# A transformer tower on one core: the all-lags correlation of the last mixing stage replaced by a bound from the odd frequencies

### Which function is being tuned?

```python
def _L1_attn_ref(x):                     # x is the layernormed state h
    B, C, L = x.shape
    xh = x[:, None]
    f = jnp.fft.rfft(xh, axis=-1)
    corr = jnp.fft.irfft(f * jnp.conj(f), n=L, axis=-1)
    top_k = int(FACTOR * math.log(L))
    weights, delay = jax.lax.top_k(corr, top_k)
    tmp_corr = jax.nn.softmax(weights, axis=-1)
    ...
    pattern = jnp.take_along_axis(xh[:, :, :, None, :], idx, axis=-1)
    delays_agg = jnp.sum(pattern * tmp_corr[..., None], axis=-2)
    return delays_agg[:, 0]

def _L1_ffn_ref(x, W_base, b_base, enc0, enc1, coefs0, coefs1, mask0, mask1):
    base = jnp.einsum('bsd,od->bso', x, W_base) + b_base
    e0 = jnp.einsum('bsd,rd->bsr', x, enc0)
    e1 = jnp.einsum('bsd,rd->bsr', x, enc1)
    ...
    decoded = jnp.einsum('bsr,eor->ebso', e0, w0) + jnp.einsum('bsr,eor->ebso', e1, w1)
    transformed = real_fourier_orthogonal_multiply(decoded)
    return base + transformed.sum(axis=0) * SCALING

h = h + _L1_attn_ref(_layernorm(h, axis=-1))
h = h + _L1_ffn_ref(_layernorm(h, axis=-1), ...)
```

### What was edited?

The lag stage no longer forms the correlation at all lags. It takes the difference of the two halves of each raw row, which holds the odd frequencies alone, folds it, transforms it, squares, adds and transforms back to 256 lags of the odd part. Per row it keeps the odd part at lag 0 and its extremes over the other lags. Their difference, times the row's 1/variance, bounds from below how far every lag's correlation lies under that of lag 0. `shift_phase` compares the least bound with 120; above it nothing more is done, else the general branch now first computes the full correlation, lag by lag. `W_base` is handed over transposed, so a weight block is one matmul of the adapters plus an addition on VectorE instead of eight matmuls; ScalarE and GpSimd split it. The stages run one tile to a slot, 18 slots in all. Lines that go are shown where they are short; the functions removed are those printed above.

```diff
-def correlation_phase(nc, d, cst, HO, vals, idxs, means, rstds, coef, whi, wlo):
+def lag_phase(nc, d, cst, HO, stats, bound, means, rstds, coef, whi, wlo):
...
+        BASES = {2 + k: k for k in range(KC)}
+        BLOCKS = {10 + j: (2 * j, 2 * j + 1) for j in range(KC)}
...
+                def load_wt(u):
+                    kc, half = divmod(u, 2)
+                    sp.dma_start(wt[:, u % 4, :], d["L1_ffn_W_base"][kc * P:(kc + 1) * P, half * 512:half * 512 + 512]).then_inc(d_wt[u % 4], 16)
...
+                for k in range(4):
...
+                def add_squares(t):
+                    pool.wait_ge(s_sq, t + 1)
+                    wait(pool, s_inv, t, 1, -1)
+                    G.tensor_tensor(power[:, t % 2, :, :], sq[:, t % 2, :, 0, :], sq[:, t % 2, :, 1, :], ALU.add).then_inc(s_pw, 1)
+                def low_block(u):
+                    pool.wait_ge(s_whi, u + 1)
+                    G.tensor_tensor(block_of(wlo, u), we[:, u % 2, :], block_of(whi, u).bitcast(F32), ALU.subtract).then_inc(s_wlo, 1)
+                def deviations():
+                    pool.wait_ge(s_mv, C)
+                    G.tensor_tensor(var[:, :], stats[:, :, 1], eps[:, :].to_broadcast([P, C]), ALU.add).then_inc(s_rs, 1)
+                    pool.wait_ge(s_rs, 1)
+                    G.tensor_tensor(rstds[:, :], var[:, :], nhalf[:, :].to_broadcast([P, C]), ALU.pow)
+                    G.tensor_copy(means[:, :], stats[:, :, 0])
+                for t in range(C + 2):
+                    if 1 <= t <= C:
+                        add_squares(t - 1)
+                    if t == 1:
+                        coefficients()
+                    if t == C + 1:
+                        deviations()
+                    for u in BLOCKS.get(t, ()):
+                        low_block(u)
+                def differences(t):
+                    V.tensor_tensor(z[:, t % 2, 0:K1], h3[:, t, 0:K1], h3[:, t, K1:L], ALU.subtract).then_inc(s_z, 1)
+                def statistics(t):
+                    for half in range(2):
+                        last = V.bn_stats(st[:, t % 2, half, :], h3[:, t, half * 512:half * 512 + 512])
+                    last.then_inc(s_ln, 1)
+                def fold_tile(t):
+                    dve.wait_ge(s_z, t + 1)
+                    wait(dve, s_t, t, 1, -1)
+                    V.tensor_copy(nop[:, 0:1], eps[:, :])
+                    V.tensor_tensor(fold[:, t % 2, 0, :], z[:, t % 2, 0:K2], z[:, t % 2, K1:K2:-1], ALU.subtract)
+                    V.tensor_tensor(fold[:, t % 2, 1, :], z[:, t % 2, 1:K2 + 1], z[:, t % 2, K1 - 1:K2 - 1:-1], ALU.add).then_inc(s_fold, 1)
+                def aggregate(t):
+                    dve.wait_ge(s_ln, t + 1)
                     V.tensor_copy(nop[:, 1:2], eps[:, :])
+                    V.bn_aggr(stats[:, t, :], st[:, t % 2, :, :]).then_inc(s_mv, 1)
+                def extremes(t):
+                    dve.wait_ge(s_inv, t + 1)
+                    V.tensor_reduce(bound[:, 0, t:t + 1], ps[:, B_I + t % 2, 1:K2], AX.X, ALU.max)
+                    V.tensor_reduce(bound[:, 1, t:t + 1], ps[:, B_I + t % 2, 1:K2], AX.X, ALU.min)
+                    V.tensor_copy(bound[:, 2, t:t + 1], ps[:, B_I + t % 2, 0:1]).then_inc(s_red, 1)
+                def add_block(u):
+                    if u < 4:
+                        dve.wait_ge(d_wt[u], 16)
+                    else:
+                        dve.wait_ge(d_wt[u % 4], 16 * (u // 4 + 1))
+                    dve.wait_ge(s_wm, u + 1)
+                    if u >= 2:
+                        dve.wait_ge(s_wlo, u - 1)
+                    V.tensor_tensor(we[:, u % 2, :], ps[:, B_W + u % 2, :], wt[:, u % 4, :], ALU.add).then_inc(s_we, 1)
+                V.memset(z[:, :, K1:K1 + 1], 0.0)
+                for t in range(C + 2):
+                    if t < C:
+                        differences(t)
+                        statistics(t)
+                        fold_tile(t)
+                        aggregate(t)
+                    if t >= 2:
+                        extremes(t - 2)
+                    for u in BLOCKS.get(t, ()):
+                        add_block(u)
...
+                def transposes(t):
+                    pe.wait_ge(s_fold, t + 1)
+                    wait(pe, s_te, t, 1, -1)
+                    for q in range(4):
+                        j, kc = divmod(q, 2)
+                        last = nc.tensor.transpose(ps[:, B_T + t % 2, q * P:(q + 1) * P], fold[:, t % 2, j, kc * P:(kc + 1) * P], ident[:, :])
+                    last.then_inc(s_t, 1)
+                def forward(t):
+                    if t == 0:
+                        pe.wait_ge(d_c, 32)
+                    pe.wait_ge(s_te, t + 1)
+                    wait(pe, s_sq, t, 1, -1)
+                    for mc in range(2):
+                        for part in range(2):
+                            n = 2 * mc + part
                             for kc in range(2):
+                                last = M(ps[:, B_F + t % 2, n * T:(n + 1) * T], fwd[:, part, kc, mc * P:(mc + 1) * P], foldT[:, t % 2, 2 * part + kc, :],
+                                         start=(kc == 0), stop=(kc == 1))
                     last.then_inc(s_f, 1)
+                def inverse(t):
+                    pe.wait_ge(s_pw, t + 1)
+                    wait(pe, s_red, t, 1, -1)
+                    for mc in range(2):
+                        last = M(ps[:, B_I + t % 2, 0:K2], power[:, t % 2, mc, :], inv[:, mc, :], start=(mc == 0), stop=(mc == 1))
                     last.then_inc(s_inv, 1)
...
                 def compose(u):
+                    kc, half = divmod(u, 2)
                     if u == 0:
                         pe.wait_ge(d_en, 32)
                         pe.wait_ge(s_wfe, 1)
                     if u >= 2:
+                        pe.wait_ge(s_we, u - 1)
+                    M(ps[:, B_W + u % 2, :], enc[:, kc * P:(kc + 1) * P], wf[:, half * 512:half * 512 + 512], start=True, stop=True).then_inc(s_wm, 1)
+                for t in range(C + 2):
+                    if t < C:
+                        transposes(t)
+                    if 1 <= t <= C:
+                        forward(t - 1)
+                    if t >= 2:
+                        inverse(t - 2)
+                    if t in BASES:
+                        base(BASES[t])
+                    for u in BLOCKS.get(t, ()):
+                        compose(u)
...
+                def evict(t):
+                    act.wait_ge(s_t, t + 1)
+                    wait(act, s_f, t, 1, -1)
+                    A(foldT[:, t % 2, :, :].rearrange("p q t -> p (q t)"), ps[:, B_T + t % 2, :], ACT.Copy).then_inc(s_te, 1)
+                def squares(t):
+                    act.wait_ge(s_f, t + 1)
+                    wait(act, s_pw, t, 1, -1)
+                    A(sq[:, t % 2, :, :, :].rearrange("p m r t -> p (m r t)"), ps[:, B_F + t % 2, :], ACT.Square).then_inc(s_sq, 1)
...
                 def high_block(u):
+                    act.wait_ge(s_we, u + 1)
+                    A(block_of(whi, u), we[:, u % 2, :], ACT.Copy).then_inc(s_whi, 1)
+                for t in range(C + 2):
+                    if t < C:
+                        evict(t)
+                    if t == 1:
+                        act.wait_ge(d_co, 16 * 4 * EF)
+                        A(mf0[:, :, :, :], m0[:, :, :, :], ACT.Copy)
+                        A(mf1[:, :, :, :], m1[:, :, :, :], ACT.Copy).then_inc(s_mf, 1)
+                    if 1 <= t <= C:
+                        squares(t - 1)
+                    if t == 10:
+                        evict_base()
+                    for u in BLOCKS.get(t, ()):
+                        high_block(u)
-def shift_phase(nc, d, cst, HO, vals, idxs, means, rstds, scale, shift):
+def shift_phase(nc, d, cst, HO, bound, means, rstds, scale, shift):
...
-                I = idxs[:, :, 0:NV]
-                v = vals[:, :, 0:NV]
-                V.tensor_tensor(ex[:, :, :], v, v[:, :, 0:1].to_broadcast([P, C, NV]), ALU.subtract).then_inc(s_d, 1)
+                link(V.scalar_tensor_tensor(least[:, :], bound[:, 1, :], -1.0, bound[:, 0, :], ALU.mult, ALU.max))
+                V.tensor_tensor(r2[:, :], rstds[:, :], rstds[:, :], ALU.mult)
+                link(V.tensor_tensor(least[:, :], bound[:, 2, :], least[:, :], ALU.subtract))
+                link(V.tensor_tensor(least[:, :], least[:, :], r2[:, :], ALU.mult))
+                link(V.tensor_reduce(flag[:, :], least[:, :], AX.X, ALU.min))
+                V.tensor_scalar(flag[:, :], flag[:, :], CLEAR, None, ALU.is_lt).then_inc(s_f, 1)
                 V.tensor_scalar(scale[:, :], rstds[:, :], 1.0, None, ALU.add)
                 V.scalar_tensor_tensor(shift[:, :], rstds[:, :], -1.0, means[:, :], ALU.mult, ALU.mult)
-                link(V.tensor_reduce(flag[:, :], I[:, :, 0], AX.X, ALU.max))
-                dve.wait_ge(s_e, 1)
-                link(V.tensor_reduce(f2[:, :], ex[:, :, 1:NV], AX.XY, ALU.max))
```

(195 more changed lines are left out.)

102 lines of the change are left out of this document (17 added, 85 removed).

### Where does the old version spend its time?

The page is one execution under the profiler, slowest core; times in us unless marked ns, Lnnn a source line. Parts: engine busy times, 40 slices in busy tenths (PEclk is TensorE's granted clock), DMA queues, the critical chain, the costliest instruction groups (busy, mean ns, idle before and its releaser), DMA issues. The chain is left out here.

```text
span 1364.2 us, 20530 instructions
## 1 busy us (share of the span) xinstructions
PE 1224.7 (90%) x6747; PEld 958.3 (70%) x6747; DVE 856.4 (63%) x1862; ACT 584.5 (43%) x1837; POOL 478.5 (35%) x535
## 2 busy tenths in 40 slices
PE   2289999999937999999999999958999998799998
PEld 2268888888824777777777777744666765688887
DVE  5777776777436777777777777646456412544442
ACT  6464344433127776767776776612222211000000
POOL 0555444544212323232332222318556410222220
PEclk8579999999978999999999999977999975799999
DMA  7112222222471211111211111115100000011111
GB/s 239 46 62 81 97 101 101 81 97 101 114 155 44 67 40 39 49 40 38 63 40 38 41 48 31 34 13 153 44 19 22 24 31 16 32 47 46 46 46 47
DMA packets 76657, 84.26 MB, mean 62 GB/s; under 512 B 26498, under 2 KB 53636, under 8 KB 76468
## 3 DMA queue, kind: packets, MB, share of 16 engines
q1 hardware_dynamic: 76596, 83.49, 19.9%
HBM read 54.11 MB, written 29.36 MB: 61 GB/s over the span
## 5 line engine op out<-in xcount | busy, mean ns | idle before, releaser
L704 POOL TENSOR_TENSOR pr<-pr,rsum 128x512 f32<-128x512 f32 x128 | 133.2, 1040 | 312.3 <-DVE rsum L737 312.3
L1062 ACT ACTIVATE pr<-ps,mx 128x128 f32<-128x128 f32 x512 | 181.1, 377 | 12.0 <-DVE mx L732 12.0
L458 PE MATMUL ps<-whi,xhi 128*128 128x512 f32 x384 | 152.2, 396 | 0.6 <-DVE xlo L281 0.6
L460 PE MATMUL ps<-whi,xlo 128*128 128x512 f32 x384 | 150.7, 392 | 0.0
L459 PE MATMUL ps<-wlo,xhi 128*128 128x512 f32 x384 | 150.6, 392 | 0.0
L730 DVE TENSOR_TENSOR ps<-ps,mask 128x512 f32<-128x512 f32 x128 | 89.4, 699 | 86.8 <-PE ps L895 86.3
L1056 ACT ACTIVATE pT<-ps 128x512 f32<-128x512 f32 x128 | 77.2, 603 | 124.3 <-PE ps L902 123.6
L201 POOL TENSOR_TENSOR qkv<-qkv,rp 128x512 f32<-128x512 f32 (+1 forms) x48 | 65.8, 1371 | 160.6 <-DVE rp L304 159.8
L1062 ACT ACTIVATION_READ_ACCUMULATOR pr<-ps,mx 128x1 f32 x512 | 111.8, 218 | 0.0
L928 PE MATMUL ps<-wohi,ohi 128*128 128x512 f32 x256 | 101.6, 397 | 2.8 <-DVE uplo L756 1.6
L1731 PE MATMUL ps<-weffhi,xhi 128*128 128x512 f32 x256 | 102.4, 400 | 1.4 <-DVE xlo L1677 1.4
(11 more groups left out here) (280 smaller groups left out, 2762.6 us busy)
## 6 DMA issues: line engine op xcount, KB each, us to landing
qkv_out<-qkv SPq DMA_DIRECT2D x48, 256.0 KB, 2.0
s4d_out<-ST SPq DMA_DIRECT2D x16, 512.0 KB, 3.2
x<-s4d_out SPq DMA_DIRECT2D x16, 512.0 KB, 3.3
q<-qkv_out SPq DMA_DIRECT2D x32, 256.0 KB, 2.5
h<-s4d_out SPq DMA_DIRECT2D x16, 512.0 KB, 4.0
out<-o SPq DMA_DIRECT2D x16, 512.0 KB, 2.6
wraw<-in_L_attn_Wq SPq DMA_DIRECT2D x1, 4096.0 KB, 18.6
woraw<-in_L_attn_Wo SPq DMA_DIRECT2D x8, 512.0 KB, 12.4
```

Of the source, the lines that this page charges most:

```text
L458: M(out, xhi[:, k, :], whi[:, k, n], start=(k == 0), stop=False)
L460: last = M(out, xlo[:, k, :], whi[:, k, n], start=False, stop=(k == KC - 1))
L704: G.tensor_tensor(tile, tile, rsum[:, (s - 1) % 2, :].unsqueeze(2).to_broadcast([P, 4, T]), ALU.mult).then_inc(s_pn, 1)
L1062: last = A(pr[:, g % 2, j, :], ps[:, B_S + g % 2, j * T:(j + 1) * T], ACT.Exp, bias=mx[:, g % 2, j:j + 1], scale=-1.0, accum_out=rsum[:, g ...
```

### How fast was the old version?

| what | before |
|---|---|
| time, median of 3 runs | 1367.84 us (1367.27 to 1373.89) |
| profiled execution, its own time | 1366.02 us |
| its span | 1364.2 us |
| mean granted TensorE clock | 0.931 |
| PE busy | 1224.7 us (90%) |
| DVE busy | 856.4 us (63%) |
| ACT busy | 584.5 us (43%) |
| POOL busy | 478.5 us (35%) |

### What was predicted before the run?

TensorE bounds the lag stage before, a ring of VectorE and TensorE after. From 930 us, 9 slots of 9 us, 6 of 12 and 18 us end near 1101; output stage near 1108, time 1312. Predicted 1310 us, range 1280 to 1334.

### What happened to the run time?

Faster: a run takes 6.7% less time than it did.

The changed kernel takes 1278.7 us (median, 1277.2 to 1280.2), the kernel before 1370.05 us in the same series: ratio 0.9331, 95% interval 0.9302 to 0.9361. The profiled execution took 1277.23 us with a span of 1275.4 us. The first 914 us and the output stage are as before (202.2 us from the output stage's start to the end, now 202.3 us). All of the gain lies between: the output stage's first work, at 1161.97 us in the earlier trace rows, now starts 88.9 us earlier. The general branch does not run.

A forecast was written before the change was run, and what follows sets the result against it.

The forecast's parts named there:

- Direction and place: Between lag stage start and output stage: TensorE is the limit, shortening is almost one for one; output stage 54 us earlier.
- the lengths of the slots: Lag stage: 9 slots of 9 us, 6 of 12, and 18 us for the last two, ending near 1101 us.
- Slots 1 to 9: Lag stage, after rings begin near 930 us: 9 slots of 9 us each, at a mixed clock.
- The overlap at the start: Start of the lag stage: masks and matrices arrive late, 15.0 us of waiting, so rings begin only near 930 us.
- The length of a ring: One lag-stage slot: 2.9 + 4 + 0.9 + 0.3 = 8.1 us at full clock, 10.6 us at the low one.
- Slots with two blocks: Lag-stage slots with two weight blocks: about 9.5 us at full clock, 13 at the low one; 6 slots put at 12.
- The last two slots: End of the lag stage: 18 us for both together, ending near 1101 us.
- The decision: Between lag and output stages: added links and the exponential moved behind it, about 2 us more; output stage near 1108 us.
- The low end of the range: Whole kernel: 1280 us if the clock is full.
- The ring: Lag stage: transposes wait for the fold, extremes for the inverse before the next tile, so VectorE and TensorE times add.
- the strongest way to slower: Bound fails for one row: general branch runs, some 21 ms, about 22,700 us in all; chance of slower 0.04.

### Why the time fell further than predicted

**Direction and place: right.** The prediction said that TensorE bounds the correlation stage, ahead of the output stage, and that a shorter stage shortens the kernel almost one for one. The output stage started 88.9 us earlier and the span fell by 88.8 us.

**The main cause of the gain: half lag, half composition.** The kernel went from 1370.05 to 1278.7 us, 91.4 us less. The new lag computation alone, with the weight blocks composed as before, gave 44.8 us (1325.1 us); the wide weight blocks alone, with the correlation at all lags kept, gave 46.7 us (1323.2 us). Most of the composition's half is not the smaller number of matmuls. The old narrow matmuls alternated between 40 and 128 rows, and each took 0.42 us. Padding the 40 rows to 128 with zeros, with nothing else changed, brought them to 0.225 us and the old kernel from 1370.4 to 1326.9 us, 43.5 us less; beside the new lag half, padded narrow blocks took 1285.3 us, only 6.6 us above the wide ones. Of the 43.5 us, the shorter matmuls at the full clock account for some 25 us (128 times 0.195 us, an estimate). The rest most likely comes from the granted clock, which was not varied by itself: in the old kernel it was 0.87, 0.79 and 0.55 in the three stretches of 25 us up to 1150 us, with TensorE counted busy throughout; padded, it was 1.00 from 1050 us to the stage's end. Why it stayed up is open.

**What failed: the lengths of the slots.** I predicted 1310 us, range 1280 to 1334, with the output stage at 1108 us; it began at 1073.1 us. Four terms of the sum make up the 35 us (26 + 4 + 10 - 5).

- Slots 1 to 9: the sum put nine rings of 9 us behind a start at 930 us, ending at 1011 us; they ended at 984.7 us, 26 us sooner. This is the step that failed most, in two places.
  - The overlap at the start. The sum gave every slot a whole ring. In fact VectorE had done the differences, statistics and folds of three tiles by 922.7 us, while TensorE waited for its matrices until 927.9 us, so the first two of the nine slots were over at 936.2 us instead of 948 us: 12 us.
  - The length of a ring. The other seven took 48.3 us instead of 63. The 9 us mixed a ring of 8.1 us at the full clock with one of 10.6 us at the low one; the clock was 1.00, and six of the seven rings took 6.74 us. VectorE's part was 3.39 us where 2.9 + 0.9 + 0.3 = 4.1 us had been put, TensorE's 3.35 us where 4 us had been put. The 4 us were a guess below 0.21 us a pass, which was a mean over 256-column passes and over narrow passes that alternate rows; a 128-column pass among its like starts 0.11 us after the one before.
- Slots with two blocks: predicted 12 us, between 9.5 us at the full clock and 13 us at the low one; measured 11.4 us on average, at a clock of 0.75. The low clock came as forecast, and with TensorE kept at work in the gaps such a slot took 9.7 us. The fit at the full clock is partly luck: differences slowed by GpSimd to 1.78 us, which the prediction did not have, offset the parts that it had too long. Where GpSimd does no split, they took 0.68 us.
- The last two slots: 18 us predicted, 8.0 us measured. They bring no new tile, so no differences, folds or transposes stand in their way: 10 us less.
- The decision: 7 us predicted, 12.1 us measured: 5 us more. VectorE waits 5.28 us for GpSimd, whose one reciprocal root of 16 columns takes 2.91 us ahead of the last split, and passing over the branch costs 4.01 us. That the longer branch code is what costs there was not tried.

The low end of the range was not the sum at the full clock either: rings of 8.1 and 9.5 us, with the other terms as they stood, add up to about 1289 us and not to 1280 us.

**The ring: right.** The prediction said that folds, transposes, forward, inverse and extremes follow one another in a ring of VectorE and TensorE. With extremes, additions and the blocks' split moved one slot later, the kernel took 1234.9 us, 43.8 us less, and a slot with two blocks fell from about 12 us to 5.6 to 7.5 us. The low clock in these slots is a smaller part: with matmuls added that kept TensorE at work in the gaps, the clock was 1.00 there and the kernel took 1270.9 us, 7.8 us less.

**The general branch: not taken,** so the strongest way to slower that the prediction named, a bound that fails for one row, did not occur.

Not separated: how much of the lag half comes from its one-row matmuls, which are gone. In the trace of the kernel before, the next matmul started 0.62 us after a one-row one, and 0.43 us after a 128-row one of the same width among its like.

### What carries over to other kernels?

Take the price of a matmul from rows of the same shape with the same neighbours; a mean over a stretch that mixes row counts and widths was almost twice too high here (0.21 us against 0.11 us a pass). Where short matmuls of few rows alternate with full ones, try padding them with zeros before restructuring anything: it gave 43.5 us here. When the bounding engine's work is cut, write down who waits for whom in one step: two engines in a ring take the sum of their times, and moving the consumer one step later gave back 43.8 us. And where a stage starts with a wait, ask which engine can already work ahead: that was worth 12 us in the first two slots.

### What did the runs show of the hardware?

A 40-row and a 128-row matmul in turn, 128 columns each in single precision, took 0.42 us from start to start, and 0.225 us once both had 128 rows. In the pair both started that far apart, the 128-row one too. The Trainium skill, TensorE: Matmul & The Clock Gate, section "LDWEIGHTS (loading the stationary operand)", says that a load's time goes by its columns and not by its rows; the trace agrees, with loads recorded at 0.29 us for the 40-row matmul and 0.30 us for the 128-row one. So the 0.42 us is no contradiction for a load by itself; loads of unequal rows may not hide behind the matmul before. The section "The mechanism" of the same page lists, for packed tiles, that loads overlap running matmuls only where the row groups differ, and says a few lines earlier that a load into the background weight buffer is pulled ahead too; the 0.225 us at equal rows, with new weights for each matmul, fits the second and not the "only" of the first. That loading is what the extra time goes to is an inference; only the dependence on the rows is shown. Whether 40-row matmuls of this width are slow by themselves, with no 128-row ones between them, was not run.

A VectorE difference of two SBUF operands took 1.78 us where GpSimd's 128x512 subtraction started just before it, 0.68 us otherwise. The Trainium skill, SBUF — State Buffer, section "SBUF: two separate sides", says that such an instruction and a GpSimd one that reads SBUF exclude each other at a shared port pair; the trace agrees.

After 4.46 us without work TensorE ran transposes and forward passes at the 1.2 GHz level (1.12 us for the four transposes), after 1.58 us or 0.81 us at the 2.4 GHz level (0.66 us). Idle time in the profile is not all that goes with a low clock: in the kernel before, the granted clock was 0.55 from 1125 to 1150 us with TensorE counted busy in all of the 25 us.
